# A two-layer decoder on one core: first loads of three stages moved, semaphores changed behind one meeting, the last feed-forward block by tile

### What does this kernel compute?

```python
x = _layernorm(x + _L0_attn_ref(x, ...))            # linear state space, gate
x = _layernorm(x + _L0_xattn_ref(ctx, ctx, x, ...)) # one head
x = _layernorm(x + _L0_ffn_ref(x, w_gate, w_up, w_down))
x = _layernorm(x + _L1_attn_ref(x, ...))            # selective scan, below
x = _layernorm(x + _L1_xattn_ref(x, ctx, ctx, ...)) # 16 heads, 77 keys
x = _layernorm(x + _L1_ffn_ref(x, rhs))             # one quantized product

def _L1_attn_ref(x, ...):
    x_in, z = split(x @ in_proj_w.T)
    x_in = silu(causal_conv(x_in) + conv_b)
    x_dbl = x_in @ x_proj_w.T                # dt, B, C
    dt = clip(softplus(dt_raw @ dt_proj_w.T + dt_proj_b), 0.0001, 10.0)
    y = _selective_scan(x_in, dt, A, Bp, Cp)
    y = (y - mu) / sqrt(var + 1e-05) * ln_g + ln_b
    return ((y + D * x_in) * silu(z)) @ out_proj_w.T
```

### What does the change do?

Five things are done. A stage's semaphores are no longer cleared at its end with a meeting of their own, but by the next stage ahead of the meeting that follows its own set-up, unless the stage holds more than 70. The last block of the feed-forward is stored by tile from ACT, and each tile's statistics follow its residual at once, in all blocks. The inner stage issues x ahead of the identity, its weights in two halves on semaphores of their own, and lets TensorE wait for the constants only at the second projection. The outer stage loads its first y in four parts, and TensorE no longer waits for the constants. The final stage's identity, query weights, two biases and first three blocks of x are allocated earlier, and the outer stage loads them from its block 1 on.

```diff
     def start(self):
         ...
-        self.nc.all_engine_barrier()
+        self.clear_passed()
+        nc.all_engine_barrier()
+
+    def clear_passed(self):
+        if Scope.passed:
+            self.nc.clear_and_free_semaphores(Scope.passed)
+            Scope.passed = []
 
     def close(self):
-        if self.sems:
-            self.nc.clear_and_free_semaphores(self.sems)
+        Scope.passed = Scope.passed + self.sems
+        if len(self.sems) > MOST_KEPT:
+            self.clear_passed()
             self.nc.all_engine_barrier()
...
 ffn_stage, scalar:
-                act.wait_ge(yok, 1 + n * NU + NU)
-                act.dma_start(yr[n], y[:]).then_inc(yst, 16)
-            act.wait_ge(yst, 1 + NB * 16)
+                if n + 1 < NB:
+                    act.wait_ge(yok, 1 + n * NU + NU)
+                    act.dma_start(yr[n], y[:]).then_inc(yst, 16)
+            for u in range(NU):
+                act.wait_ge(yok, 1 + (NB - 1) * NU + u + 1)
+                act.dma_start(yr[NB - 1, :, u], y[:, u]).then_inc(yst, 16)
+            act.wait_ge(yst, 1 + (NB - 1 + NU) * 16)
 ffn_stage, vector:
                 for u in range(NU):
                     dve.wait_ge(dmm, 1 + n * NU + u + 1)
                     nc.vector.scalar_tensor_tensor(out=x[:, u], ...).then_inc(res, 1)
-                for u in range(NU):
                     dve.wait_ge(res, 1 + n * NU + u + 1)
                     nc.vector.bn_stats(nn.st[:, u, 0], x[:, u]).then_inc(nn.stats, 1)
...
 inner_stage, sync:
+            sp.dma_start(x[:], xr[0]).then_inc(xin, 16)
             sp.dma_start(idn[:], ident).then_inc(idl, 16)
-            sp.dma_start(x[:], xr[0]).then_inc(xin, 16)
-            for t, v in ((win, win_t...[:, :, 0:DI]), (cw, conv_w), (cb, conv_b), (xp, xp_t), (wd, dtw),
-                         (bd, dtb), (al, a_log), (isb, sel_b)):
+            for h in range(2):
+                cols = slice(h * DI // 2, (h + 1) * DI // 2)
+                sp.dma_start(win[:, :, cols], win_t...[:, :, cols]).then_inc(wnl[h], 16)
+            for t, v in ((cw, conv_w), (cb, conv_b), (al, a_log), (xp, xp_t), (wd, dtw), (bd, dtb), (isb, sel_b)):
                 sp.dma_start(t[:], v).then_inc(cst, 16)
 inner_stage, tensor:
             def project(n, c):
+                if n == 0 and c % (CB // 2) == 0:
+                    pe.wait_ge(wnl[c // (CB // 2)], 17)
 ...
             def x_proj(m):
+                if m == 0:
+                    pe.wait_ge(cst, 1 + 7 * 16)
 ...
-                    if n == 0:
-                        pe.wait_ge(cst, 1 + 8 * 16)
...
 outer_stage, sync:
             def store(m):
+                if m:
+                    sp.wait_ge(q["st"], 1 + m * 16)
+                if 1 <= m <= 3:
+                    sp.dma_start(hand["x"][:, m - 1], xo[m - 1]).then_inc(q["fxl"], 16)
+                if m == 4:
+                    sp.dma_start(hand["wq"][:], wq.rearrange("(k p) e -> p k e", p=P)).then_inc(q["fcl"], 16)
+                    for t, w in ((hand["idn"], ident), (hand["bq"], bq), (hand["bo"], bo)):
+                        sp.dma_start(t[:], w).then_inc(q["fcl"], 16)
                 sp.wait_ge(q["ook"], 1 + m * NU + NU)
                 sp.dma_start(xo[m], o[:]).then_inc(q["st"], 16)
             def front(n, v):
-                load_y(0, 0, 0)
+                for k in range(CB // 2):
+                    sp.dma_start(y[:, 0, k:CB:CB // 2], yv[:, k:CB:CB // 2, 0:TB]).then_inc(q[f"yq{k}"], 16)
 outer_stage, gpsimd, half_sums:
+                    if n == 0:
+                        pool.wait_ge(q[f"yq{k}"], 17)
                     nc.gpsimd.tensor_tensor(yh[:, k], y[:, v, k], y[:, v, k + CB // 2], ALU.add).then_inc(q["ys"], 1)
 outer_stage, tensor:
-            pe.wait_ge(q["cst"], 1 + 16 * 5)
+            pe.wait_ge(q["mset"], 2)
...
 final_stage, sync:
-            sp.dma_start(idn[:], ident).then_inc(ldi, 16)
-            load_x(0)
-            sp.dma_start(wqs[:], w(wq)).then_inc(ldq, 16)
-            sp.dma_start(bqs[:], bq).then_inc(ldb, 16)
-            sp.dma_start(bor[:], bo).then_inc(ldc, 16)
-            load_x(1)
             sp.dma_start(rhs[:], w(rhs_t)).then_inc(ldr, 16)
             sp.dma_start(wos[:], w(wo_)).then_inc(ldo, 16)
-            load_x(2)
```

More of the change, by code:

```diff
@@ L32 @@
 LV = 7
+MOST_KEPT = 70
 Q16 = 32767.0
@@ L37 @@
 class Scope:
+    passed = []
     def __init__(self, nc, ctx, stage):
@@ L1678, in inner_stage @@
         ust = [s.sem("ust0"), s.sem("ust1")]
+        wnl = [s.sem("wnl0"), s.sem("wnl1")]
         nok, ak, bq, br, bv, bl, bt, bd1, bm, vt = [s.sem(n) for n in ("nok", "ak", "bq", "br", "bv", "bl", "bt", "bd1", "bm", "vt")]
@@ L1701, in _ @@
         def _(sp):
+            sp.dma_start(x[:], xr[0]).then_inc(xin, 16)
             sp.dma_start(idn[:], ident).then_inc(idl, 16)
-            sp.dma_start(x[:], xr[0]).then_inc(xin, 16)
-            for t, v in ((win, win_t.rearrange("(k p) e -> p k e", p=P)[:, :, 0:DI]), (cw, conv_w), (cb, conv_b), (xp, xp_t), (wd, dtw),
-                         (bd, dtb), (al, a_log), (isb, sel_b)):
+            for h in range(2):
+                cols = slice(h * DI // 2, (h + 1) * DI // 2)
+                sp.dma_start(win[:, :, cols], win_t.rearrange("(k p) e -> p k e", p=P)[:, :, cols]).then_inc(wnl[h], 16)
+            for t, v in ((cw, conv_w), (cb, conv_b), (al, a_log), (xp, xp_t), (wd, dtw), (bd, dtb), (isb, sel_b)):
                 sp.dma_start(t[:], v).then_inc(cst, 16)
@@ L1945, in _ @@
         def _(dve):
-            dve.wait_ge(cst, 1 + 8 * 16)
+            dve.wait_ge(cst, 1 + 7 * 16)
             nc.vector.tensor_scalar(al[:], al[:], 5.0, None, ALU.min).then_inc(nok, 1)
@@ L2530, in _, with outer_stage @@
                                     nc.vector.tensor_tensor(Z[:, zed(n) % RZ], a, Cm[:, ci(n)], ALU.mult).then_inc(cd, 1)
-def outer_stage(nc, ln_g, ln_b, skip, wout_t, y_d, u_d, z_d, x3_d, x4_d):
+def outer_stage(nc, ln_g, ln_b, skip, wout_t, y_d, u_d, z_d, x3_d, x4_d, hand, ident, wq, bq, bo):
     with ExitStack() as ctx:
@@ L2549, in outer_stage @@
         names = ("cst", "yin0", "yin1", "uin", "zin", "xin0", "xin1", "mm", "ctr", "sqd", "vm", "sd", "rs", "nr", "gb", "du", "gz", "om", "ook",
-                 "st", "seen", "zs", "win", "ys", "qs")
+                 "st", "seen", "zs", "win", "ys", "qs", "mset", "yq0", "yq1", "yq2", "yq3", "fcl", "fxl")
         q = {n: s.sem(n) for n in names}
@@ L2618, in _ @@
             blocks(front, pair, back)
+            sp.wait_ge(q["fxl"], 1 + 3 * 16)
+            sp.wait_ge(q["fcl"], 1 + 4 * 16)
             sp.wait_ge(q["st"], 1 + (NB - 1 + NU) * 16)
@@ L2622, in _ @@
         def _(pool):
-            nc.gpsimd.memset(mean[:], 1.0 / DI).then_inc(q["cst"], 16)
-            nc.gpsimd.memset(eps[:], EPS).then_inc(q["cst"], 16)
+            nc.gpsimd.memset(mean[:], 1.0 / DI).then_inc(q["mset"], 1)
+            nc.gpsimd.memset(eps[:], EPS).then_inc(q["mset"], 1)
             def gate(n, v):
@@ L2632, in half_sums @@
             def half_sums(n, v):
-                pool.wait_ge(q[f"yin{v}"], 1 + (n - v) * 8 + 16)
+                if n:
+                    pool.wait_ge(q[f"yin{v}"], 1 + (n + v) * 8)
                 pool.wait_ge(q["mm"], 1 + n)
                 for k in range(CB // 2):
+                    if n == 0:
+                        pool.wait_ge(q[f"yq{k}"], 17)
                     nc.gpsimd.tensor_tensor(yh[:, k], y[:, v, k], y[:, v, k + CB // 2], ALU.add).then_inc(q["ys"], 1)
@@ L2702, in _ @@
         def _(act):
-            act.wait_ge(q["cst"], 1 + 16 * 5)
+            act.wait_ge(q["mset"], 3)
+            act.wait_ge(q["cst"], 1 + 16 * 3)
             def squares(n, v):
@@ L2813, with final_stage @@
 HB4 = P // HD
-def final_stage(nc, x4_d, ident, wq, bq, wo_, bo, rhs_t, keep, out_d):
+def final_stage(nc, x4_d, hand, wo_, rhs_t, keep, out_d):
     SC = 1.0 / float(np.sqrt(np.float32(HD)))
@@ L2823, in final_stage @@
         s = Scope(nc, ctx, "fi")
-        idn = s.sb("idn", [P, P])
-        wqs, wos = s.sb("wq", [P, KD, D]), s.sb("wo", [P, KD, D])
-        bqs, bor, eps = s.sb("bq", [P, KD]), s.sb("bo", [P, D]), s.sb("eps", [P, 1])
+        idn, wqs, bqs, bor, x = [hand[n] for n in ("idn", "wq", "bq", "bo", "x")]
+        wos, eps = s.sb("wo", [P, KD, D]), s.sb("eps", [P, 1])
         rhs = s.sb("rhs", [P, KD, D])
@@ L2831, in final_stage @@
         kbd = s.sb("kbd", [P, B, KD, HK])
-        x, xt = s.sb("x", [P, NX_, NU, D]), s.sb("xt", [P, KD, TB])
+        xt = s.sb("xt", [P, KD, TB])
         qt = s.sb("qt", [P, KD, TB])
@@ L2845, in final_stage @@
         scp = s.ps("scp", [P, KD, D])
-        ldi, ldq, ldo, ldr, ldb, ldc = [s.sem(n) for n in ("ldi", "ldq", "ldo", "ldr", "ldb", "ldc")]
+        ldo, ldr = s.sem("ldo"), s.sem("ldr")
         xin = [s.sem(f"xin{v}") for v in range(NX_)]
@@ L2906, in _ @@
             nc.gpsimd.memset(kbd[:], 0.0).then_inc(zero, 1)
-            pool.wait_ge(ldc, 17)
             for n in range(NB):
@@ L2919, in _ @@
         def _(pe):
```

(14 more changed lines are left out.)

### What does the profiler show before the change?

How to read it: one execution, slowest core, us unless ns; L and a number is a source line. 1 busy time by engine, 2 the same in 40 slices (tenths; PEclk the granted TensorE clock), 3 DMA queues, 4 the chain that set the end, 5 groups by cost and what they waited for, 6 DMA issues and landing times. The chain is left out here.

```text
span 4920.1 us, 49550 instructions
## 1 busy us (share of the span) xinstructions
PE 4214.1 (86%) x16120; PEld 2396.0 (49%) x16120; DVE 3491.7 (71%) x3891; ACT 2223.4 (45%) x3966; POOL 2661.4 (54%) x1559
## 2 busy tenths in 40 slices
PE   8998987799999369979938888888898888978887
PEld 6776875444444124433314555555555543435554
DVE  5554338522377555559878999999999997955677
ACT  1211114322254721037755766666766664523343
POOL 4544966000033011028868999999999986622221
PEclk9999996699999679989969999999999998999999
DMA  3332225222377765435552151151251216630110
GB/s 108 101 94 70 82 83 188 86 103 103 114 285 289 312 230 205 154 110 185 198 209 76 67 177 64 65 174 63 68 171 65 69 41 262 234 122 9 35 35 35
DMA packets 365218, 632.02 MB, mean 128 GB/s; under 512 B 67382, under 2 KB 152919, under 8 KB 352930
## 3 DMA queue, kind: packets, MB, share of 16 engines
q1 hardware_dynamic: 327906, 585.84, 34.0%
q10 hardware_dynamic: 37056, 43.00, 2.4%
HBM read 400.60 MB, written 228.15 MB: 128 GB/s over the span
## 5 line engine op out<-in xcount | busy, mean ns | idle before, releaser
L2308 POOL TENSOR_TENSOR sc_X<-sc_Bm,sc_w 128x1024 f32<-128x1024 f32 x512 | 1192.9, 2368 | 102.7 <-DVE sc_A L2484 39.8
L2432 PE MATMUL sc_yp<-sc_Z,sc_idn 128*128 128x512 f32 x1408 | 674.5, 602 | 22.6 <-DVE sc_Z L2489 20.8
L1375 PE MATMUL ff_ps<-ffn_R,hand_w 128*128 128x512 f32 x1536 | 662.9, 594 | 0.7 <-ACT ffn_R L1414 0.7
L2330 ACT ACTIVATE sc_A<-sc_dt,keep_A 128x1024 f32<-128x1024 f32 x512 | 575.0, 1123 | 164.6 <-DVE sc_Z L2489 83.9
L1375 PEld LDWEIGHTS ff_ps<-ffn_R,hand_w 128*128 128x128 f32 x1536 | 292.1, 191 | 366.0 <-issue 364.0
L2360 ACT ACTIVATE sc_hT<-sc_tp,sc_ct 128x128 f32<-128x128 f32 x1280 | 362.7, 366 | 175.1 <-PE sc_tp L2412 174.0
L2432 PEld LDWEIGHTS sc_yp<-sc_Z,sc_idn 128*128 128x128 f32 x1408 | 249.4, 192 | 274.5 <-issue 211.7
L2419 PEld LDWEIGHTS sc_yp<-sc_idn,sc_hT 128*128 128x128 f32 x2560 | 306.6, 192 | 112.7 <-ACT sc_hT L2360 80.4
L2419 PE MATMUL sc_yp<-sc_idn,sc_hT 128*128 128x128 f32 x2560 | 318.2, 278 | 15.1 <-ACT sc_hT L2360 15.1
L2489 DVE TENSOR_TENSOR sc_Z<-sc_A,sc_Cm 128x1024 f32<-128x1024 f32 x256 | 313.5, 1225 | 8.8
L2484 DVE TENSOR_TENSOR_SCAN sc_A<-sc_A,sc_X 128x1024 f32<-128x1024 f32 x128 | 292.2, 2282 | 30.9 <-ACT sc_A L2330 26.7
(11 more groups left out here) (423 smaller groups left out, 8095.2 us busy)
## 6 DMA issues: line engine op xcount, KB each, us to landing
sc_Bm<-d_xd SPq DMA_DIRECT2D x64, 512.0 KB, 7.8
ffn_gate_d<-ff_o SPq DMA_DIRECT2D x96, 256.0 KB, 2.3
ffn_up_d<-ff_o SPq DMA_DIRECT2D x96, 256.0 KB, 6.4
ffn_g_d<-ff_z SPq DMA_DIRECT2D x24, 1024.0 KB, 6.7
ffn_R<-ffn_up_d SPq DMA_DIRECT2D x22, 1024.0 KB, 13.3
sc_Cm<-d_xd SPq DMA_DIRECT2D x44, 512.0 KB, 8.3
ffn_R<-ffn_g_d SPq DMA_DIRECT2D x19, 1024.0 KB, 10.4
hand_x<-d_x SPq DMA_DIRECT2D x16, 1024.0 KB, 7.2
```

The source lines that it names most:

```text
L1375: last = nc.tensor.matmul(ps[:, 2 + t % 6], w[:, k, h * P:(h + 1) * P], xt[:, n, k], start=(k == 0), stop=(k == KD - 1))
L2308: nc.gpsimd.tensor_tensor(X[:, k % RX], Bm[:, n], w[:, j % 2], ALU.mult).then_inc(db, 1)
L2330: nc.scalar.activation(A[:, k % 2], dt[:, j % 2], ACT.Exp, scale=keepA[:, n:n + 1]).then_inc(ex, 1)
L2432: last = nc.tensor.matmul(yp[:, e * TB:(e + 1) * TB], idn[:], Z[:, zed(n) % RZ, e * TB:(e + 1) * TB], start=(n == FIRST), stop=(n == NS - 1))
```

### What were the times without the change?

| what | before |
|---|---|
| time, median of 3 | 4922.24 us (4918.29 to 4922.49) |
| profiled execution: its time, its span | 4921.85 us, 4920.1 us |
| PE busy | 4214.1 us (86%) |
| DVE busy | 3491.7 us (71%) |
| POOL busy | 2661.4 us (54%) |
| ACT busy | 2223.4 us (45%) |
| mean granted TensorE clock | 0.938 |

### What did the forecast say?

The prediction took the core, where the change acts, to be bound by stage openings, with nothing computing until a first load lands; 4 + 1.8 + 3.7 + 6 + 5 = 20.5 us gave 4902 us, range 4894 to 4910.

### What happened to the run time?

About level: a run takes 0.38% less time than it did.

The changed kernel takes 4905.1 us, the median of its runs, against 4922.24 us: a ratio of 0.9962, 95% interval 0.9952 to 0.9972, which is 13.8 to 23.6 us. One run of 16,445 us at a granted clock of 0.396 was a disturbed one and is left out of the ratio. The profiled execution took 4904.68 us, with a span of 4902.9 us.

What follows compares the result with a forecast made beforehand.

Steps and rivals of the forecast that it cites:

- The final stage's loads: Final stage's opening: with identity, weights and x already in SBUF, TensorE's wait for x goes, 6 us.
- the rival: Four early transfers hold up the out-projection's own loads some 5 us in each of four blocks: 4922 us; within 0.2%, chance 0.07.
- The inner stage's opening: Inner stage's first projection: with only half the weights needed, the transposed block is the limit; 1.7 us, perhaps 2 (1.8 summed).
- Feed-forward's end: Feed-forward's last block: three of four statistics move under the matmuls, about 1.8 us; four stores give 2.3 us; together 4 us.
- The meetings: Stage seams: six of seven lose one of three meetings, estimated at 0.8 us each, 5 us in all.
- The outer stage's y in four parts: Out-projection's opening: three of four half sums lie under the load by quarters, about 3.7 us, and the shift lasts.

### Why was the prediction right in its sum, and where its terms were off?

The prediction added up five terms to 20.5 us and gave 4902 us, in a range from 4894 to 4910. Measured were 4905.1 us, a ratio of 0.9962 (0.9952 to 0.9972), so 18.7 us with an interval from 13.8 to 23.6. Read from the traces, with one part put back at a time, the terms make about 16 us. That the sum came out is partly luck: three terms were too large, by some 3, 2 and 1 us, one was too small by 2, and the range was 16 us wide.

**The cause of the gain is time taken out of the openings and ends of stages, where next to nothing computes.** The largest part, 5.9 of the 16 us, is the final stage finding its first inputs already loaded. In the profiles of the two kernels the feed-forward stage starts 1.7 us earlier, the inner stage 6.7, the scan 12.3, the outer stage 12.7, the final stage 13.7, and the end comes 17.2 us earlier. The scan, the longest loop (1516 us in both, not the prediction's 1,900), gave nothing.

The whole times can't size the parts. Taken as ratios to the kernel before, putting back the final loads, the meetings, the inner opening, feed-forward's end or the single load of y cost 9, 6, 7, 4 and 3 us, each uncertain by some 7 us; and the scan, the same code in all eight profiles, took from 1512.9 to 1521.3 us. So the sizes below are those of the traces.

- *The final stage's loads, 6 us predicted.* Right. With these loads put back into the final stage, the first scores came 5.9 us later after the stage's start, 27.3 against 21.5 us. The previous stage hid the early transfers, as the prediction had it from the order of issue: from its second block's first skip addition to its eighth's it took 203.9 us with them and 204.0 with these loads put back, so the rival, in which they hold up that stage's own loads by 5 us a block, is out.

- *The inner stage's opening, 1.8 us predicted.* Right in the mechanism, too small. With the old order put back, the first projection started 12.6 us into the stage against 10.1, and again the constants ended its wait. The end of the stage moved more, by 3.4 to 4.5 us (its last store of u at 357.6 us against 353.1 to 354.2 in the kernels with the new order). What adds the last one or two microseconds within the stage stays open.

- *Feed-forward's end, 4 us predicted.* The three statistics gave 1.65 us, as said (1.8). The store by tile was over-sized: the prediction took 2.3 us from another seam, the one ahead of the final stage, where a store by tile and the meetings take 5.9 us. Here the stretch from the last normalization to the next stage went from 8.25 to 6.89 us only, by 1.4. With both put back the kernel spent 14.6 us from the last residual to the next stage against 11.4: 3.3 us. In the changed kernel the inner stage starts 1.5 us later behind its predecessor's last normalization than the final stage does, 6.9 against 5.4 us, and the trace's semaphore events say why. The seam ahead of the inner stage keeps its clearing and meeting, 0.95 us; and TensorE, the last to arrive, sets sixteen semaphores there against twelve, one every 0.15 us, which is 0.6 us more.

- *The meetings, 5 us predicted.* Over-sized twice: about 3 us. The prediction said that six of seven seams lose a meeting and that one costs 0.8 us, a share of 5.9 us cut by estimate, with no row of its own. With the meetings put back, the seams ahead of ssm, attn0, feed-forward, the outer and the final stage took 0.6 to 0.7 us more each. The one ahead of the inner stage took the same (POOL idle 66.45 us in both), because the feed-forward stage, with 81 semaphores, is over the limit of 70 just as the inner stage is, and keeps its meeting: five seams, not six.

- *The outer stage's y in four parts, 3.7 us predicted.* This is the step that failed: the shift was to last, since "DVE fills the blocks behind". The four parts did bring DVE's first centring (the mean subtracted from y) 4.1 us forward, and the same block gave 3.6 of them back. POOL's half sums of the next block, which had run under a reciprocal and ended ahead of DVE's eight scalings (y times the reciprocal), now waited for that block's y, the fourth 2 MB load in the queue, and fell on the scalings: these took 9.07 us instead of 4.90. With that y issued one place earlier, ahead of u, they took 4.90 us, the next step, the skip additions, started 3.8 us sooner, and the shift did last: the stage's last normalization ended 309.6 us behind its first instruction instead of 313.4 (313.9 before). The whole time, a ratio of 0.9959 against 0.9962, doesn't resolve this. With y in one load again, little was lost: the skip additions came 0.6 us later. And what fills the blocks behind is rather TensorE, busy for 269.1 of their 276.0 us in the kernel before, than DVE with 242.7.

The scalings show how two engines, DVE (VectorE) and POOL (GpSimd), meet. Alone, one scaling took about 0.61 us; beside a half sum of POOL the results came 1.67 us apart (ACT, which takes them one by one, started at 4072.78, 4074.45, 4076.13 and 4077.81), and POOL's four sums took 6.29 us instead of 4.93. The loads under them are not the cause: they ran at 409 GB/s while the half sums lay beside the scalings, and at 409 to 410 under the scalings of 4.90 us in the kernel with y issued earlier. The kernel before shows the same in its loop: in its second block the scalings took 7.08 us, with half sums beside the first 3.5 us of them, and in its fourth, with none, 4.91. The Trainium skill (SBUF — State Buffer, "Who interferes with whom") states that a VectorE instruction with two inputs in SBUF contends with a GpSimd instruction that reads SBUF. The same section of the Trainium skill calls the pair of ports that the two engines share an exclusive lock. The trace agrees: the scalings read y and the reciprocal from SBUF and nearly tripled, and a scaling and a half sum together took 1.67 us, near the 1.84 that the two take one after the other. The reciprocal, with one input, took 3.35 us in the kernel before, with half sums beside it for 1.5 us, and 3.35 in the changed kernel with almost none.

The granted clock of TensorE could have made part of the gain, and in sum it did not. Between the profiles of the two kernels, the feed-forward's first 48 products went from 23.13 to 20.87 us (granted clock 0.77 and 1.00 over their first 10 us) and the final stage's first query products from 14.00 to 16.30 (1.00 and 0.61 over their first 6 us): a gain and a loss of 2.3 us each that cancel. In the slow case the clock stood at the lower of its two levels, 1.2 GHz, for the first 4.7 us of the query products and then rose to 2.4. Over all eight profiles the feed-forward's products took 22.6 to 23.4 us in six kernels and 20.87 in two, the changed one and the one with feed-forward's end put back; the query products took 14.00 us in two, the kernel before and the one with y in one load, and 16.1 to 16.5 in the rest. Neither follows a part of the change. I had first put the slow query products down to the early loads; with these loads late again they took 16.13 us, which ended that. Nor is it the idle time: ahead of the final stage TensorE was idle for 9.96 us in the changed kernel and for 9.97 in the one with y in one load, and then made the same sixteen transposes. What sets the level at a stage's first matmuls was not found out.

### What carries over to other kernels?

Loads moved ahead of a seam are worth the wait that they end, nearly in full, if the stage before has room in its queue: 5.9 of 6 us here. When a first step is brought forward, look which engine works beside the next one: here the queue still delivered the second block at its old pace, and the helper engine that waited for it ran into the engine on the first block's path and took back 3.6 of 4.1 us. Fetching what the helper needs one place earlier kept them. And count what a condition in the code lets through: two stages, not one, were over the limit of 70 semaphores.

### What did the runs show of the hardware that was not expected?

DVE's scaling of one 128x512 tile, two SBUF inputs, goes from about 0.61 to 1.67 us while POOL adds two such tiles; a DVE reciprocal, one input, is not touched (3.35 us with up to 2.5 us of half sums beside it). A meeting of all engines with the semaphores cleared ahead of it costs 0.6 to 0.7 us at each of the five seams where it was taken out. TensorE sets a semaphore every 0.15 us and is the last at such a meeting: sixteen took it from 2106.0 to 2108.45 us in the changed kernel, while ACT had set its sixteen by 2106.95. And a stage's first matmuls ran at a granted clock of 0.61 or of 1.00 over 6 us in kernels whose code there is the same, worth 2.3 us: a single pair of profiles can't size a term that small without looking at the granted clock of the stretch.
